# Attention and quantised linear layer on one core: order of the small pieces between the score steps

### What is the reference?

```python
def reference(x, w_q, w_k, w_v, w_o, weight, bias, delta_w, delta_act):
    xn = _layernorm(x, axis=-1)
    x = x + attn(xn, w_q, w_k, w_v, w_o) + ffn(xn, weight, bias, delta_w, delta_act)
    return x

# attn:
    scores = jnp.einsum('bqhd,bkhd->bhqk', q, k) * scale
    weights = jax.nn.softmax(scores, axis=-1)
    out = jnp.einsum('bhqk,bkhd->bqhd', weights, v)
    return out.reshape(B, S, D_MODEL) @ w_o.T
# ffn:
    x_q = mxfp4_pseudo_quant(x, delta_act)
    w_q = mxfp4_pseudo_quant(weight, delta_w.reshape(-1, 1))
    return jnp.einsum('bsd,od->bso', x_q, w_q) + bias
```

### Which lines change?

SyncE used to queue the loads of row operands and score operands of the head three ahead in one block, and then the store of the reciprocals and the loads of the attention tile. Now the score operand loads come behind the attention tile's. VectorE takes the reciprocals after step 3 instead of 4. GpSimd splits the attention tile before it splits the shift, not after. The shift is turned at step 12 instead of 11, and the first piece of the output product comes at step 10 instead of 12.

```diff
-INVERSE_T = 4
-TILE_TURN, SHIFT_TURN = (2, 1), (11, 1)
-QUANT, OUT = ((4, 1), (7, 1)), ((12, 1), (14, 1))
+INVERSE_T = 3
+TILE_TURN, SHIFT_TURN = (2, 1), (12, 1)
+QUANT, OUT = ((4, 1), (7, 1)), ((10, 1), (14, 1))
...
-            def load_head(g, s):
-                load_row_operands(g, s)
-                load_score_operands(g, s)
-
...
                 if g and g + SLOTS - 1 < NG:
                     sp.wait_ge(s_pv, g)
-                    load_head(g + SLOTS - 1, (g - 1) % SLOTS)
+                    load_row_operands(g + SLOTS - 1, (g - 1) % SLOTS)
                 if g:
                     store_inverses(g - 1)
                 if g >= H:
...
                         sp.dma_start(a_inv[:, k], inverse_rows(b * H + k * (H // KK), H // KK, cols)
                                      ).then_inc(s_al, 16)
+                if g and g + SLOTS - 1 < NG:
+                    load_score_operands(g + SLOTS - 1, (g - 1) % SLOTS)
                 if g < NG - 1:
                     load_shift(g + 1, (g + 1) % SLOTS)
...
                 pool.tensor_tensor(y_tail[:, g] if f < 0 else f_sum[:], f_sum[:], f_quant[:, 1], ALU.add).then_inc(s_fb, 1)
-                if g < NG - 1:
-                    split_shift(g + 1)
                 if f >= 0:
                     pool.wait_ge(s_al, 3 * 16 * (f + 1))
...
                     pool.tensor_tensor(a_split[:, 1], a_tile[:], a_split[:, 0], ALU.subtract).then_inc(s_an, 1)
+                if g < NG - 1:
+                    split_shift(g + 1)
```

### What does the profiler show before the change?

The page is one execution under the profiler, slowest core; times in us unless marked ns, Lnnn a source line. Parts: engine busy times, 40 slices in busy tenths (PEclk is TensorE's granted clock), DMA queues, the critical chain, the costliest instruction groups (busy, mean ns, idle before and its releaser), DMA issues.

```text
span 2618.4 us, 65233 instructions
## 1 busy us (share of the span) xinstructions
PE 2563.8 (98%) x26424; PEld 704.6 (27%) x26424; DVE 2465.7 (94%) x2416; ACT 2455.2 (94%) x4734; POOL 1012.1 (39%) x1733
## 2 busy tenths in 40 slices
PE   7999999999999999999999999999999999999999
PEld 4552222222222222222222222222222222222223
DVE  6779999999999999999999999999999999999983
ACT  5558999999999999999999999999999999999996
POOL 3113333233323443344344434443444344335442
PEclk9999999999999999999999999999999999999999
DMA  4641101110111111111111111111111111221111
GB/s 150 171 125 34 31 24 35 33 35 22 33 33 44 34 39 46 45 33 41 46 43 34 41 47 43 33 43 47 43 32 43 51 50 41 51 51 47 45 27 48
DMA packets 127301, 124.98 MB, mean 48 GB/s; under 512 B 42812, under 2 KB 109948, under 8 KB 126520
## 3 DMA queue, kind: packets, MB, share of 16 engines
q1 hardware_dynamic: 127000, 120.80, 16.9%
HBM read 85.66 MB, written 34.46 MB: 46 GB/s over the span
## 4 chain that ended last, share of the span: by engine, by line
PE 93%; ACT 4%; DVE 1%; issue 0%; POOL 0%; DMA 0%; SPq 0%; DVEq 0%; POOLq 0%; ACTq 0%
PE ps_o L949 43%; PE ps_s L986 39%; PE ps_s L833 3%; ACT probs L770 3%; PE ps_s L974 2%; PE ps_s L966 2%; ACT o_raw L759 1%; PE ps_m L851 1%; PE ps_m L869 1%; PE ps_s L959 1%; PE ps_s L840 0%; PE ps_s L885 0%; PE ps_s L1046 0%; PE ps_m L808 0%; PE ps_o L808 0%
## 5 line engine op out<-in xcount | busy, mean ns | idle before, releaser
L1249 DVE TENSOR_REDUCE maxes<-ps_m 128x1 f32<-128x1024 f32 x2048 | 2349.2, 1215 | 75.8 <-PE ps_m L869 64.4
L770 ACT ACTIVATE probs<-ps_s 128x512 f32<-128x512 f32 x4096 | 2215.8, 596 | 46.7 <-PE ps_s L986 16.5
L949 PE MATMUL ps_o<-probs,vall 128*17 128x256 f32 x16384 | 1272.4, 385 | 0.0
L986 PE MATMUL ps_s<-qop,kop 50*128 50x512 f16 x4096 | 1247.5, 382 | 18.2 <-ACT probs L770 13.0
L869 PE MATMUL ps_m<-kop,qop 48*128 48x512 f16 x4096 | 1249.2, 383 | 8.2 <-DVE maxes L1249 4.4
L986 PEld LDWEIGHTS ps_s<-qop,kop 50*128 50x128 f16 x4096 | 254.2, 94 | 916.0 <-ACT probs L770 718.7
L949 PEld LDWEIGHTS ps_o<-probs,vall 128*17 128x17 f32 x16384 | 281.2, 95 | 716.3 <-issue 412.6
L619 POOL TENSOR_TENSOR f_sum<-f_sum,f_quant 128x256 f32<-128x256 f32 x64 | 47.4, 740 | 759.6 <-ACT f_quant L782 759.6
L869 PEld LDWEIGHTS ps_m<-kop,qop 48*128 48x128 f16 x4096 | 251.5, 94 | 42.7 <-DVE maxes L1249 30.3
L622 POOL TENSOR_TENSOR f_sum<-f_sum,f_quant 128x256 f32<-128x256 f32 x48 | 35.0, 729 | 295.0 <-ACT f_quant L782 295.0
L833 PE MATMUL ps_s<-a_tail,w_split 128*128 128x512 f16 x384 | 94.4, 383 | 3.9 <-DVE a_tail L1175 2.3
(11 more groups left out here) (156 smaller groups left out, 1304.5 us busy)
## 6 DMA issues: line engine op xcount, KB each, us to landing
qop<-parts SPq DMA_DIRECT2D x384, 64.0 KB, 2.3
kop<-parts SPq DMA_DIRECT2D x384, 64.0 KB, 2.4
parts<-split SPq DMA_DIRECT2D x64, 256.0 KB, 2.2
probs<-x SPq DMA_DIRECT2D x16, 512.0 KB, 4.0
f_x<-x SPq DMA_DIRECT2D x64, 128.0 KB, 2.2
attn<-o_raw SPq DMA_DIRECT2D x252, 32.0 KB, 1.7
a_raw<-attn SPq DMA_DIRECT2D x48, 128.0 KB
a_inv<-inverses SPq DMA_DIRECT2D x96, 64.0 KB
```

What stands on the lines that cost most here:

```text
L770: act.activation(probs[:, (KB * g + t) % PROBS, j], score_bank(g, t, j), ACT.Exp, scale=SCALE).then_inc(s_pr, 1)
L949: mm = pe.matmul(ps_o[32 * j:32 * j + VE, cols], value_rows(g, t), probs[:, (KB * g + t) % PROBS, j, cols], start=(t == 0 and half == 0), ...
L986: pe.matmul(score_bank(g, t, j), kop[0:KS, u, t * P:(t + 1) * P], qop[0:KS, u, j * QC:(j + 1) * QC], start=True, stop=True).then_inc(s_sc, 1)
L1249: dve.tensor_reduce(maxes[:, par, tile, p:p + 1], ps_m[:, bank], AX.XY, ALU.max).then_inc(s_mx, 1)
```

### How long did it take before?

| quantity | value |
|---|---|
| median of 3 runs | 2621.56 us (2621.28 to 2621.77) |
| profiled execution, its own time | 2620.14 us |
| its span | 2618.4 us |
| TensorE busy | 2563.8 us (98%) |
| VectorE busy | 2465.7 us (94%) |
| ScalarE busy | 2455.2 us (94%) |
| GpSimd busy | 1012.1 us (39%) |
| 1400 to 2000 us: TensorE, VectorE, ScalarE busy | 593.40, 587.32, 586.37 us of 600 |

### What happened to the run time?

The kernel now needs 0.54% more time.

| | before | after |
|---|---|---|
| median | 2621.39 us (2621.28 to 2621.77) | 2636.63 us (2635.14 to 2637.11) |
| ratio, 95% interval | | 1.0054 (1.0043 to 1.0066) |
| span of the profiled execution | 2618.4 us | 2633.9 us |

The kernel became slower by 15.2 us, 0.54% (0.43 to 0.66%), where 9 us less were forecast.

A forecast was written before the change was run, and what follows sets the result against it. The limit was taken to alternate between VectorE (2.27 us a step) and ScalarE (2.16) from the sixteenth head on. Shorter stretches were to save 7 to 11 us in 48 heads, giving 2612.5 us, range 2605 to 2621.

The forecast's parts named there:

- the inputs come in time: Sums land at 1517.75 us, reciprocal about 1518.4; attention split ends near 1529, three microseconds ahead of use near 1532.
- what the change was to save: ScalarE's wait, put down to VectorE's lag, mostly goes: 0.15 to 0.23 us a head, 7 to 11 in 48 heads.
- The reciprocal moved up: VectorE's reciprocal comes two maxima earlier, from 1520.69 to about 1518.4 us, with its sums landing at 1517.75.
- the late sums: Sums land late against 0.65 us margin; VectorE stalls 0.2 us in each of 63 heads: about 2634 us; slower 0.10.
- The shift's later turn: Turning the shift later still leaves three steps for its load.

### Why was the prediction wrong?

**The main cause of the loss.** The kernel walks through 64 heads, each in 16 steps, and from head 16 on the first piece of the output product, moved from step 12 to step 10, needs an attention tile that GpSimd splits in three instructions. In the last head, and only there, TensorE came to this piece before its tile was split. It waited 2.08 us for GpSimd, and its granted clock fell from 1.00 to 0.50 (1.2 GHz) and stayed there for 27 us, from 2587.0 to 2614.3 us. With this one piece of the last head back at step 12 and all the rest of the change kept, the kernel took 2620.94 us, as the kernel before (ratio 0.9998, 0.9988 to 1.0008). With this one piece alone moved in the kernel before, it took 2635.19 us as the median of ten executions; one of them, with no trace, took 2620.55 us, and why it was spared is open.

**How 2 us became 15.** With ten unread matmuls put into the gap, the piece was as late as before but the clock stayed at 1.00, and the kernel took 2624.82 us: 11.8 of the 15.2 us were gone. In the traces, the work from the start of this piece to the end takes 46.7 us at the lower clock and 34.6 us with the gap filled, so about 12 us are the half clock. The wait is 2.1 us. The rest, about 1 us, lies within the spread of the executions: in the profiled one, the changed kernel is already 1.4 us later in the middle of the run. In the last head there are no row scores, yet TensorE at the lower level is the slowest engine: a score pair with its values takes 1.95 us for 1.09 us, and ScalarE, which sets the pace otherwise, waits 0.86 us in most pairs. The forty value matmuls behind them took 4.38 us for 2.35. The Trainium skill, page "TensorE: Matmul & The Clock Gate", section "What's actually happening", has the clock set by how busy TensorE has recently been. The fall inside an idle stretch agrees with that. Recorded busy time alone does not show what brings the clock back: TensorE was recorded as busy for 27.08 of the 27.30 us at 0.50.

**The step that failed first: the inputs come in time.** The prediction checked this in a head in the middle of the run, where it had GpSimd's split end some three microseconds ahead of the piece, and carried it to all 48 heads. In that head it held: the split ended at 1530.28 us and TensorE began the piece at 1533.14. But the last head isn't like the others. Its three GpSimd instructions take 2.78, 1.27 and 2.59 us and not 0.73, 0.40 and 0.67, because VectorE works through the tail of the output beside them. With VectorE's second tail split held back until GpSimd had ended, they took 0.73, 0.40 and 0.67 us, and the kernel, with the piece at step 10, took 2621.92 us (ratio 1.0001, 0.9992 to 1.0011). The Trainium skill, page "SBUF — State Buffer", section "SBUF: two separate sides", says that GpSimd and some instructions of VectorE, those with two SBUF inputs among them, take one pair of ports in turns, each for a whole instruction. The trace agrees in that GpSimd's product, 0.73 us elsewhere, began at 2580.29 under a VectorE product that ended at 2582.48 and ended itself at 2583.07. How the records divide waiting and working is not shown.

All of this stood in the trace before. There the last head had the same slow split, in GpSimd's timeline,

```profile
2583.11 2.60 POOL L633 TENSOR_TENSOR a_split<-a_tile,a_split 128x256 f16<-128x256 f32 x1
```

with its end at 2585.71 us, and in TensorE's timeline the score pair behind which step 10 puts the piece:

```profile
2583.17 0.60 PE L986 MATMUL ps_s<-qop,kop 50*128 50x512 f16 x2
```

It ends at 2583.77. The piece would have to wait 2585.71 - 2583.77 = 1.9 us; 2.08 were measured. At step 12, where TensorE began it at 2588.07, the same tile had 2.4 us in hand. The prediction had no term for such a wait, nor for the clock behind it.

**The second step that failed: what the change was to save.** ScalarE waits 0.23 us once a head. The prediction took this wait for the work of VectorE, which falls behind in the five steps without a piece, and expected 7 to 11 us from shorter stretches. The wait did not shrink, it moved with the piece that turns the shift: it stands two exponentials behind the shift copy, at step 11 before and at step 12 after, and a head takes 37.573 us before and 37.571 us after. With half of the keys left out of VectorE's maxima in the kernel before, each took 0.69 us and not 1.2, and the wait of 0.23 us and the 37.573 us a head stayed. So VectorE neither makes this wait nor sets the pace, though it is busy for 587 of 600 us.

How the shift piece makes the wait is read from the trace before. The three score banks are handed out in a fixed order, and the shift takes one between the two score pairs of step 11. TensorE's timeline from there, with the row scores left out (start us, us):

```profile
1534.55 0.39 PE L986 MATMUL ps_s<-qop,kop 50*128 50x512 f16 x1
1534.99 0.39 PE L986 MATMUL ps_s<-qop,kop 50*128 50x512 f16 x1
1535.31 0.62 PE L949 MATMUL ps_o<-probs,vall 128*17 128x256 f32 x8
1535.86 0.39 PE L986 MATMUL ps_s<-qop,kop 50*128 50x512 f16 x1
```

The second score of the pair begins 0.44 us behind the first, and not 0.22 as in other pairs, since its bank is free only when ScalarE ends the exponential ahead of the shift copy. The values and the next pair come later by as much, and by then ScalarE has used up its two scores. That the fixed order is what makes the wait is argued from these rows; a kernel with the shift piece left out or given a bank of its own wasn't tried.

**What held.** The reciprocal moved up without a stall: VectorE's idle time ahead of it in the heads between 800 and 2500 us is zero, so the late sums, named as the strongest way to a slower kernel, did not happen. The 0.2 us a head that the prediction gave them is not worked out from a row, and that the time named with it, about 2634 us, lies near the measured one is chance. The shift's later turn cost nothing that the 2620.94 us with only the last piece put back would show.

### What carries over to other kernels?

When work is moved ahead in a loop, read the margin of its input in the first and the last turn as well as in one of the middle: the last turn has other neighbours, and here its GpSimd instructions took up to four times as long. A wait of TensorE has to be priced with the clock that may follow it, 15 us for 2 us here, and a few unread matmuls in the gap are worth a try where the gap can't be closed. An engine that is busy for 98% and has idle gaps needn't be the one that sets the pace: see whether the wait moves along with the piece in question before its removal is put into a sum.

### What did the runs show of the hardware?

- The granted clock fell to 0.50 within a gap of 2.08 us in TensorE's work, and it stayed there for 27.3 us (2587.0 to 2614.3), although TensorE was recorded as busy for 27.08 of 27.30 us. With the one piece alone moved in the kernel before, the gap was 2.08 us again and the clock 0.50 from about 2586.0 to 2613.3 us, 27.3 us too. The same head without the gap ran the same matmuls at 1.00.
- GpSimd's product, copy and subtraction of 128x256 took 0.73, 0.40 and 0.67 us while VectorE took maxima out of the score banks or stood idle, and 2.78, 1.27 and 2.59 us beside VectorE's products and a copy of up to 112x2048 in SBUF. VectorE lost as well: its copy of 112x2048 took 1.63 us beside GpSimd and 1.23 us alone, its product of 48x2048 2.78 and 2.29 us.
